# Mamba towers: the residual add moves from VectorE into the output projection's matmul group

### What does this kernel compute?

```python
res = hid + res                              # the residual stream, B.r in the kernel
h   = rms(res, norm_w)
xz  = h @ in_proj.T ; u, z = split(xz)
yf  = ssm_dir(u, z, forward weights)         # conv, silu, x and dt projections, scan over 16 states, D skip, gate
yb  = ssm_dir(reversed u, reversed z, backward weights)
hid = (yf + yb) @ out_proj.T                 # 384 -> 192, added to res at the next layer's start
```

### Which lines change?

The residual half r is multiplied by an identity and opens the PSUM accumulation group of the output projection; the three matmuls with w_out follow in the same group. ScalarE copies the sum over r, in slots 2 and 3 behind its other pieces of the slot. VectorE's two adds of a window are gone.

```diff
@@ scalar engine
+            def take_out(m, b, blk):
+                act.wait_ge(s["out_full"], 2 * b + m + 1)
+                act.activation(B.r[:, m, columns(blk)], pair(OUTS[m], blk)[0:KD, 0:TN], ACT.Copy)\
+                    .then_inc(s["radd_done"], 1)
@@ scalar engine, window
                     for at in here:
                         if at[0] not in ("A>", "xn"):
                             piece(*at)
+                    for name, b, _, at in pieces(n, it, lay, blk):
+                        if name in OUTS:
+                            take_out(int(name[1]), b, at)
@@ scalar engine, behind the last window
+            for m in range(ND):
+                take_out(m, BLOCKS - 1, NB - 1)
@@ vector engine
-            def add_out(m, b, blk):
-                dve.wait_ge(s["out_full"], 2 * b + m + 1)
-                rv = B.r[:, m, columns(blk)]
-                dve.tensor_tensor(rv, rv, pair(OUTS[m], blk)[0:KD, 0:TN], ALU.add).then_inc(s["radd_done"], 1)
-
             def window(it, lay, blk):
                 for n in range(STEPS):
                     step(it, lay, blk, n)
-                    for name, b, _, at in pieces(n, it, lay, blk):
-                        if name in OUTS:
-                            add_out(int(name[1]), b, at)
@@ tensor engine, project
                 to = claim_pair(OUTS[m], blk, "radd_done", 2 * b + m + 1)
+                pe.matmul(to[0:KD, 0:TN], B.ident[0:KD, 0:KD], B.r[:, m, columns(blk)], start=True, stop=False)
                 for c in range(ND3):
                     last = pe.matmul(to[0:KD, 0:TN], w_out[:, c, m * KD:(m + 1) * KD], yz[:, chunk(c)],
-                                     start=(c == 0), stop=(c == ND3 - 1))
+                                     start=False, stop=(c == ND3 - 1))
```

More of the change, by code:

```diff
@@ L697, in window @@
                     step(it, lay, blk, n)
-                    for name, b, _, at in pieces(n, it, lay, blk):
-                        if name in OUTS:
-                            add_out(int(name[1]), b, at)
             over(dve, window)
             gate(BLOCKS - 1, NB - 1)
-            for m in range(ND):
-                add_out(m, BLOCKS - 1, NB - 1)
         @block.tensor
```

### What did one profiled run look like?

The page is one execution under the profiler, slowest core; times in us unless marked ns, Lnnn a source line. Parts: engine busy times, 40 slices in busy tenths (PEclk is TensorE's granted clock), DMA queues, the critical chain, the costliest instruction groups (busy, mean ns, idle before and its releaser), DMA issues. The chain is left out here.

```text
span 22710.2 us, 226470 instructions
## 1 busy us (share of the span) xinstructions
PE 17723.2 (78%) x54822; PEld 9718.9 (43%) x54822; DVE 19222.5 (85%) x13547; ACT 14024.6 (62%) x27720; POOL 16901.3 (74%) x9340
## 2 busy tenths in 40 slices
PE   4337888888888888888888888878788878788869
PEld 2125444444444444444444444444444444444446
DVE  3434999999999999999999999999999999999952
ACT  3434666666666666666666666666666666666631
POOL 2323888888888888888888888888888888888830
PEclk7668999999999999999999999999999999999989
DMA  0001333333333333333333333333333333333310
GB/s 18 0 11 45 95 94 95 95 93 95 95 93 95 96 94 94 95 95 94 96 95 93 95 96 93 95 96 94 94 95 95 94 95 95 93 95 95 94 49 4
DMA packets 932150, 1897.90 MB, mean 84 GB/s; under 512 B 117228, under 2 KB 133624, under 8 KB 930008
## 3 DMA queue, kind: packets, MB, share of 16 engines
q1 hardware_dynamic: 930680, 1881.85, 30.1%
HBM read 1865.49 MB, written 15.93 MB: 83 GB/s over the span
## 5 line engine op out<-in xcount | busy, mean ns | idle before, releaser
L465 POOL TENSOR_TENSOR tw_W<-tw_dtu,tw_Bs 128x864 f32<-128x864 f32 x6144 | 12355.2, 2020 | 3283.5 <-DVE tw_E L673 3217.7
L736 PE MATMUL tw_y<-tw_G,ident 128*128 128x512 f32 (+1 forms) x24576 | 10217.0, 541 | 3270.0 <-DVE tw_G L678 3236.4
L673 DVE TENSOR_TENSOR_SCAN tw_E<-tw_E,tw_W 128x864 f32<-128x864 f32 x6144 | 12013.4, 1955 | 733.7 <-ACT tw_E L545 628.9
L545 ACT ACTIVATE tw_E<-tw_dt,tw_A 128x288 f32<-128x288 f32 x18432 | 8268.8, 492 | 4124.1 <-DVE tw_G L678 4107.6
L736 PEld LDWEIGHTS tw_y<-tw_G,ident 128*128 128x128 f32 x24576 | 4379.9, 189 | 8329.9 <-DVE tw_G L678 4908.8
L678 DVE TENSOR_TENSOR tw_G<-tw_E,tw_Cs 128x864 f32<-128x864 f32 x6144 | 6499.7, 1058 | 743.8 <-DVE tw_E L673 40.2
L777 PE MATMUL tw_pairs<-tw_upad,tw_diag 128*128 128x288 f32 x9216 | 2463.0, 409 | 0.0
L777 PEld LDWEIGHTS tw_pairs<-tw_upad,tw_diag 128*128 128x128 f32 x9216 | 1739.8, 189 | 618.6
L602 ACT ACTIVATE tw_ucz<-tw_pairs,tw_vecs 128x288 f32<-128x288 f32 x1152 | 577.6, 501 | 1609.0 <-PE tw_pairs L777 1607.8
L767 PE MATMUL tw_pairs<-tw_xn,tw_w_in 96*128 96x288 f32 x4608 | 1248.4, 406 | 12.9 <-POOL tw_xn L497 12.9
L767 PEld LDWEIGHTS tw_pairs<-tw_xn,tw_w_in 96*128 96x128 f32 x4608 | 875.5, 190 | 342.6 <-POOL tw_xn L497 14.3
(11 more groups left out here) (254 smaller groups left out, 12555.7 us busy)
## 6 DMA issues: line engine op xcount, KB each, us to landing
tw_Bs<-tw_kept SPq DMA_DIRECT2D x3072, 288.0 KB, 4.3
tw_Cs<-tw_kept SPq DMA_DIRECT2D x3072, 288.0 KB, 3.6
tw_w_in<-in_t_w_in SPq DMA_DIRECT2D x24, 576.0 KB, 5.0
tw_kept<-tw_dbc SPq DMA_DIRECT2D x384, 36.0 KB, 2.2
em_x<-in_xT SPq DMA_DIRECT2D x4, 1728.0 KB, 7.7
tw_w_out<-in_t_w_out SPq DMA_DIRECT2D x24, 288.0 KB, 3.8
ce_w<-in_c_w SPq DMA_DIRECT2D x2, 2880.0 KB, 19.2
tw_w_x<-in_t_w_x SPq DMA_DIRECT2D x24, 192.0 KB
```

Source lines behind the costliest of these rows:

```text
L465: pool.tensor_tensor(W[:, n % RING, :].rearrange("p (c t) -> p c t", c=ND3), dtu[blk % 2][:, d, :].rearrange("p (c t) -> p c t", c=ND3), B ...
L545: last = act.activation(E[:, n % 2, chunk(c)], dt[blk % 2][:, d, chunk(c)], ACT.Exp, scale=A[:, d, c, n % NST:n % NST + 1])
L673: dve.tensor_tensor_scan(h, h, w, 0.0, ALU.mult, ALU.add).then_inc(s["H_done"], 1)
L736: last = pe.matmul(y[:, lo:hi], B.ident[:], G[:, n % RING, lo:hi], start=False, stop=(n == STEPS - 1), skip_group_check=True)
```

### How long did it take before?

| | |
|---|---|
| time, median of 3 runs | 22720.81 us (22713.79 to 22730.06) |
| the profiled execution: its time / span in the trace | 22712.21 us / 22710.2 us |
| VectorE (DVE) busy | 19222.5 us, 85% |
| TensorE (PE) busy, matmuls | 17723.2 us, 78% |
| GpSimd (POOL) busy | 16901.3 us, 74% |
| ScalarE (ACT) busy | 14024.6 us, 62% |
| mean granted clock of TensorE | 0.965 |

### What did the forecast say?

From yz to the exp the scan needs, TensorE's unbroken chain was taken to set the pace. Removed adds and ScalarE's copies counted nothing; 191 windows x 0.97 = 185 us on 22720.8 gave 22906 us, range 22870 to 22935.

### Faster or slower?

The kernel now needs 0.56% more time.

The changed kernel takes 22849.78 us (22845.23 to 22854.57, 6 runs) against 22723.96 us of the kernel before on the same chip: ratio 1.0056, 95% interval 1.0043 to 1.0069, or 126 us more.

A forecast was written before the change was run, and what follows sets the result against it.

The forecast's parts named there:

- VectorE's adds inside the chain are worth nothing: VectorE between yz and its stall: removing two 0.441 us adds, at most 0.88 us a window, only reaches the stall earlier.
- ScalarE's copies cost nothing: ScalarE, output projection: its two added copies fall where it waited for VectorE before, so they were given nothing.
- The stall grows from 3.3 to about 5 us: VectorE's scan at L673, waiting for ScalarE's exp: its wait should grow from 3.3 to about 5 us a window.
- Behind the stall, 17 steps and the next yz go unchanged: Window's part after VectorE's long wait for ScalarE's exp: 17 steps and the next yz were to keep their time.
- 191 windows x 0.97 us: TensorE's unbroken chain: four identity matmuls of 0.243 us add 0.97 us in each window with an output projection, 185 us.

### Why was the prediction right on the path and too high in the sum?

**The cause.** The kernel is slower because each window has an unbroken chain of TensorE work between the gate that makes yz and the last convolution, with Silu and the next exp behind it, and the identity matmuls lie in this chain. They add 0.98 us to a typical window (102.42 to 103.40 us); 191 windows would make 187 us, and 126 us were measured, because other costs, in three of a layer's eight windows, shrank at the same time. With the identity matmul alone taken out of the changed kernel the window went back to 102.41 us and the kernel to 22700.86 us; with it made twice the window took 104.37 us and the kernel 23049.59 us.

**VectorE's adds inside the chain are worth nothing.** Right. From yz to the end of VectorE's long wait for ScalarE's exp (the stall) it took 48.61 us with VectorE copying and with VectorE idle, and 47.63 us in the kernel before and in the one with neither adds nor identity. VectorE is 85% busy on the average, but in this part it waits for ScalarE's exps, which stand behind TensorE's convolutions.

**ScalarE's copies cost nothing.** Right for a typical window: with the identity matmul it took 103.40 us with ScalarE copying and with VectorE copying, and without it 102.41 us with ScalarE's copies and 102.42 us with VectorE's adds. ScalarE waits 341.4 us for TensorE in front of 328 of these copies, in time in which it waited for VectorE before.

**The stall grows from 3.3 to about 5 us.** Too much: VectorE's scans wait 4.3 us a window for ScalarE's exps, and the wait spread. The long one stayed at 3.18 us, and four of 0.24 to 0.30 us came ahead of it. The idle time in front of the scans rose from 733.7 to 959.9 us, 1.2 us a window. About 5 us is what 3.3 us, the 0.97 us and both adds in full make, but VectorE's busy time fell by only 43 us, from 19222.5 to 19179.4 us, or 0.2 us a window. Back to back its instructions overlap (a product of 1.06 us is followed after 0.97 us), and in front of a wait they do not.

**"Behind the stall, 17 steps and the next yz go unchanged".** This step failed, in the windows that are not typical. Behind the stall the kernel before had one gap of mostly 0.46 to 0.5 us on VectorE in each of three of a layer's eight windows, and these went away when its program became shorter. That made the part behind the stall 24.6 us shorter in the sum of those windows (about 0.35 us a window each), and the changed kernel with a wait and a write of one number where each add had stood had them back: 91 gaps instead of 8, and 22894.8 us against 22854.09 us of the changed kernel beside it.

**"191 windows x 0.97 us".** The size per window was right, but as a sum over all windows this term failed too: the forecast took them for alike. At 10 of 23 layer starts of the kernel before TensorE's clock was at half in the part that sets the time, against 2 in the changed kernel (4 in a second trace of it). No run shows that the change brings this about, so this part of the outcome may be luck. The windows between those starts and the stall behind them grew by 3.0 us in sum where 23 x 0.98 = 22.5 us was due: 19.5 us less.

**The sum.** 191 x 0.98 = 187 us, less 24.6 and 19.5 us, less about 3.5 us ahead of the stall in the other two kinds of untypical window, is 140 us, which is what the towers' windows grew in the traces. Outside of them the changed kernel's trace is 6.6 us shorter (the towers begin 12 us earlier, and what follows takes longer), which gives the 133 us between the spans. The medians differ by 126 us. Why the towers begin earlier was not tried: the two traces of the changed kernel have their first scan at 2028.6 and 2030.5 us, the five others at 2040.8 to 2043.6 us.

**What stays open.** When in a layer's turn the clock falls. It falls at all 21 turns of the loop in every trace, but how many layers start at the half clock ranged widely: 10 in the kernel before, 2 and 4 in the changed kernel, 14 with VectorE copying, 20 without the identity matmul, 12 with it twice, 13 with the stand-ins. It doesn't follow the gaps alone, for the kernel without the identity matmul had 8 gaps and 20 such starts. The range of 22870 to 22935 us had no room for either effect: 65 us for a kernel with 21 turns of a loop, at each of which the clock can cost nothing or 1.5 to 3.1 us.

### What carries over to other kernels?

Find the one wait of the repeating unit that ends last, and follow it back to an engine that has no idle gap in front of it: added work on that engine was paid in full here, 0.98 us for 0.97 us, and work taken from VectorE in the same stretch brought nothing, though it is the busiest engine on average. Price it over several units that stand at different places of the loop body, not over one: here 71 of 191 windows had costs of their own, which changed with the length of VectorE's program and with the moment at which the clock fell. A forecast that rests on one clean window should have a range wide enough for the loop's turns.

### What did the runs show of the hardware?

- A gap, mostly of 0.46 to 0.5 us, on VectorE between two instructions of its own, for which mostly no other engine is named, at places fixed by the length of its program: 91 with the adds, with copies in their place and with stand-ins of 0.06 us, 8 without. The Trainium skill, Runtime: NRT & Kernel Launch, section Instruction fetch mechanics, says that an engine's instructions are refilled in blocks of 256 and that crossing a block is mostly hidden. The traces fit that: in the kernel before all 91 products behind a gap have an instruction transfer from 0.5 us before to 2 us behind their start, against 12% of all products, and fewer than one in ten of the 987 such transfers comes with a gap. That the refill causes the gap is not tested by itself.
- TensorE idle for about 2 to 3.5 us at a layer's turn, and a granted clock of 0.50 at all 21 turns, ahead of the gate at some and behind it at others: the eight matmuls behind the gate took up to 3.46 us or 1.83 us. One program had 2 starts at the half clock in one trace and 4 in another. The Trainium skill, TensorE: Matmul & The Clock Gate, Part 1, says that the gate follows how busy the array has recently been, and that the number of slow matmuls at a kernel's start varies from run to run for one kernel. Here the clock fell where TensorE had been idle, and a like variation shows at the layers' starts (2 and 4 of 23).
- fp32 matmuls of 288 columns cost 0.24 us each in an unbroken chain, with 96 rows of identity weights as with 128 rows of w_out: two took 0.49 us, from 10025.05 to 10025.54.
